# In each pair of attention matmuls, the block for the next head's maxima comes before the score

## What was changed

Within each pair of the group, the wait for a maxima bank and the maxima matmul of the next head now come before the score's wait and matmul. The last head, which has no next one, keeps its order. Banks, semaphores and their counts stay as they are.

```diff
             for q in range(QC):
-                self.scores(pe, H, kt, q)
                 if T < NH:
                     at = slot(QC * kt + q)
                     self.bank_free(pe, H, at)
                     self.maxima(self.m_ps[m_bank(H, at)], T, (kt + LEAD) % KT, q)
+                self.scores(pe, H, kt, q)
                 if beside:
                     beside(QC * (kt - G * u) + q)
```

## The computation

```python
q, k, v = (proj(w_q), proj(w_k), proj(w_v))            # [b, 16, 2048, 32]
scores = jnp.einsum('bhqd,bhkd->bhqk', q, k) * SCALE
probs = jax.nn.softmax(scores, axis=-1)
attn = jnp.einsum('bhqk,bhkd->bhqd', probs, v)
...
x = x + 0.5 * ffn(layernorm(x))
x = x + attention(layernorm(x))
x = x + 0.5 * ffn(layernorm(x))
```

## Where the time went without the edit

| what | value |
|---|---|
| time, median of 3 | 2971.15 us (2968.48 to 2972.31) |
| the profiled execution | 2973.73 us |
| its span | 2971.9 us |
| TensorE (PE) busy | 2902.3 us, 98% |
| VectorE (DVE) busy | 2038.9 us, 69% |
| ScalarE (ACT) busy | 1596.2 us, 54% |
| GpSimd (POOL) busy | 1382.4 us, 47% |
| mean granted TensorE clock | 0.993 of full |

### Its profile

How to read it: one execution, slowest core, us unless ns; L and a number is a source line. 1 busy time by engine, 2 the same in 40 slices (tenths; PEclk the granted TensorE clock), 3 DMA queues, 4 the chain that set the end, 5 groups by cost and what they waited for, 6 DMA issues and landing times. The chain is left out here.

```text
span 2971.9 us, 38475 instructions
## 1 busy us (share of the span) xinstructions
PE 2902.3 (98%) x14528; PEld 1940.8 (65%) x14528; DVE 2038.9 (69%) x3036; ACT 1596.2 (54%) x2847; POOL 1382.4 (47%) x522
## 2 busy tenths in 40 slices
PE   7999998999999999999999999999999989999999
PEld 6888886887755555555555555555555458887887
DVE  5555555777788787878787888788888445555553
ACT  5444433332276666666666666666666644333333
POOL 0000000000089898988898988888888720000000
PEclk9999999999999999999999999999999999999999
DMA  4110112565398999898999898989898872222210
GB/s 184 30 56 29 29 34 79 185 197 169 123 224 199 226 202 231 200 234 198 228 204 229 202 232 201 228 203 231 203 228 208 212 209 57 57 57 57 57 29 29
DMA packets 189274, 459.97 MB, mean 155 GB/s; under 512 B 90272, under 2 KB 91296, under 8 KB 148768
## 3 DMA queue, kind: packets, MB, share of 16 engines
q0 software_dynamic: 36720, 267.40, 39.1%
q1 hardware_dynamic: 152368, 190.11, 22.4%
HBM read 121.91 MB, written 67.63 MB: 64 GB/s over the span
## 5 line engine op out<-in xcount | busy, mean ns | idle before, releaser
L918 DVE TENSOR_REDUCE att_row_max<-bank 128x1 f32<-128x512 f32 x2048 | 1255.3, 681 | 313.8 <-PE bank L989 313.7
L973 ACT ACTIVATE att_p<-bank 128x512 f32<-128x512 f32 x2048 | 1035.6, 629 | 411.9 <-PE bank L985 404.8
L874 POOL TENSOR_TENSOR att_acc<-att_acc,att_p 128x2048 f32<-128x2048 f32 x217 | 1063.4, 4901 | 34.3 <-ACT att_p L973 29.7
L985 PE MATMUL bank<-att_q,att_k 98*128 98x512 f32 x2048 | 849.6, 416 | 14.0 <-ACT att_p L973 9.2
L989 PE MATMUL bank<-att_k,att_q 96*128 96x512 f32 x2048 | 809.7, 397 | 11.0 <-DVE att_row_max L918 11.0
L985 PEld LDWEIGHTS bank<-att_q,att_k 98*128 98x128 f32 x2048 | 384.6, 188 | 391.4 <-issue 202.7
L1016 PE MATMUL bank<-att_p,att_v 128*32 128x512 f32 x4096 | 495.1, 600 | 0.0
L563 ACT ACTIVATE ffn_hid<-bank,up_s 128x512 f32<-128x512 f32 x256 | 176.1, 688 | 534.2 <-PE bank L591 519.8
L516 DVE TENSOR_TENSOR ffn_hid_lo<-ffn_hid,ffn_hid_hi 128x512 fp32r<-128x512 f32 x256 | 174.6, 687 | 376.5 <-ACT ffn_hid_hi L566 376.4
L989 PEld LDWEIGHTS bank<-att_k,att_q 96*128 96x128 f32 x2048 | 389.9, 190 | 61.7 <-DVE att_row_max L918 13.3
L591 PE MATMUL bank<-hi,ffn_up_w 128*128 128x512 f32 x1024 | 402.0, 393 | 3.8 <-DVE lo L189 3.8
(11 more groups left out here) (111 smaller groups left out, 2225.6 us busy)
## 6 DMA issues: line engine op xcount, KB each, us to landing
att_dma_acc<-att_p POOLq DMA_DIRECT2D x225, 1024.0 KB, 8.9
att_dma_acc<-att_dma_acc POOLq DMA_DIRECT2D x30, 1024.0 KB, 12.2
x<-x_after_ffn SPq DMA_DIRECT2D x16, 1024.0 KB, 7.5
att_q<-q_hi SPq DMA_DIRECT2D x64, 256.0 KB, 4.1
att_k<-k_hi SPq DMA_DIRECT2D x64, 256.0 KB, 10.1
x_after_ffn<-x_out SPq DMA_DIRECT2D x8, 1024.0 KB, 9.6
q_hi<-qkv_o_hi SPq DMA_DIRECT2D x32, 256.0 KB, 2.0
q_lo<-qkv_o_lo SPq DMA_DIRECT2D x32, 256.0 KB, 2.3
```

Of the source, the lines that this page charges most:

```text
L874: self.nc.gpsimd.tensor_tensor(self.acc[H % 2][:], a[:], self.prob[kt % PR][:], ALU.add).then_inc(self.summed, 1)
L918: self.nc.vector.tensor_reduce(self.row_max[odd][:, qt, q:q + 1], m[:], axis=AX.X, op=ALU.max).then_inc(self.m_read, 1)
L973: self.nc.scalar.activation(self.prob[kt % PR][:, q * CH:(q + 1) * CH], self.s_ps[(UNITS * H + kt * QC + q) % SR][:], ACT.Exp, scale=SCALE ...
L985: self.nc.tensor.matmul(self.s_ps[i % SR][:], self.k_st[H % NB][0:KM, kt * P:(kt + 1) * P], self.q_st[H % NB][0:KM, q * CH:(q + 1) * CH], ...
```

## Expected

The prediction took TensorE as the bound: with no matmul added or removed, only waits could move, and these were expected to stay within a few microseconds. It gave 2971 us, range 2963 to 2981 us, with 0.70 for within 0.2%.

## On the chip

Change in run time: -0.33%.

| kernel | median | executions | range |
|---|---|---|---|
| before | 2972.14 us | 7 | 2968.48 to 2974.15 us |
| changed | 2960.48 us | 7 | 2957.61 to 2968.06 us |

The ratio is 0.9967, with a 95% interval of 0.9956 to 0.9978: the change is worth 0.33%, or 9.8 us of 2972 (6.5 to 13.1 us). This ratio is estimated over all executions; the two medians differ by 11.7 us. The forecast was "no change".

The account below looks back on a forecast made before the run.

Parts of the forecast that it names:

- No term changes sign: Plain group: VectorE's 0.39 us slack stays; the fifth exponential and eighth score both come about 0.23 us later, so no wait appears or vanishes.
- the reckoning for a plain group: VectorE's fourth reduction ends at 3.21 us, the eighth maxima matmul starts at 3.60 us; both move 0.23 us forward, slack stays 0.39 us.
- the pause of 0.30 us behind ScalarE's copy in the second group of a head: TensorE's 0.53 us between starts instead of 0.23 stays before a score; 32 such places (about 10 us) stay within a few microseconds.
- The way to the slower side: Exponentials ending 0.33 us later feed GpSimd's additions late, holding ScalarE in one group per head: 11 us, 2982 us; slower chance 0.17.
- idle time as all there was to win: TensorE is busy nearly all the time; its score matmuls had only 14.0 us of idle time before them, 9.2 us from ScalarE.

## Afterwards

### Why the prediction was wrong

The prediction said 2971 us, no change; measured were 2960.48 us against 2972.14 us, 0.33% less. Its range of 2963 to 2981 us lay too high as well.

**The main cause**, which the prediction did not have at all, is the transposition of the maxima that stands behind the last pair in the seventh of the eight groups of each head. It needs a bank that VectorE frees with the fifth reduction of the group, and a short extra reduction of VectorE puts that one back by 0.13 us. With the maxima matmul last in the pair, TensorE arrives 0.18 us too early; with the score last, that matmul fills the time. The group fell from 6.10 to 5.91 us in each of 30 heads, 30 x 0.19 = 5.7 us. With the new order in this group alone, the kernel took 4.8 us less (2.1 to 7.4 us). With the old order kept and only VectorE's short reduction done earlier, the group fell to 5.97 us and the kernel took 3.9 us less (1.2 to 6.5 us). With both, the group took 5.92 us, no less than with the new order alone. So the new order hides a wait for VectorE, which is about six tenths of the gain. Moving the transposition between the two value products instead brought nothing (ratio 1.0007, 0.9998 to 1.0016): it was free of the wait there, but cost 0.32 us in that place.

**The step that failed** is "No term changes sign": slack that stays inside a plain group was taken as slack everywhere, and waits at the ends of the special groups were put at nothing. The prediction compared the start of the last matmuls of a plain group with the times their banks come free, and beside it looked only at the copy in the second group. For two instructions that swap places, what precedes the pair and what follows it see a difference: the first of the pair moves up 0.34 us against what goes before, the last one puts 0.23 us between the maxima matmul and whatever comes next. It did not ask in which groups something follows that waits for one of the two engines, or precedes them on one. The fifth group is the second such place: ScalarE first copies the softmax sums, and its first exponential starts 0.77 us into the group in either order. Before, the score had come at once and its exponential would have started at 0.62 us as in other groups, so the copy cost 0.15 us; now the score comes 0.34 us later, the exponentials of other groups start at 0.85 us, and the copy costs nothing. That group fell from 5.88 to 5.79 us, which over 30 heads would be 2.9 us. With the new order there alone the group did fall to 5.80 us, but the whole kernel measured a ratio of 1.0000 (0.9991 to 1.0009), so this share rests on the trace, and no run took the copy away to test its cause.

**Right** was the reckoning for a plain group: VectorE's slack before the eighth maxima matmul was to stay at 0.39 us. In the changed kernel the first reduction starts 0.53 us into the group, the fourth ends at 0.53 + 4 x 0.61 = 2.97 us, and the matmul starts at 3.37 us: 0.40 us. On ScalarE's side the eighth score went from 3.39 to 3.62 us and the fifth exponential from 2.54 to 2.78 us (starts, medians), both about 0.23 us later as forecast. The six other groups gained only 0.04 us per head together, and with the new order in these alone the kernel measured a ratio of 0.9993 (0.9984 to 1.0002).

**Right** also was that the pause of 0.30 us behind ScalarE's copy in the second group of a head would stay. It is 0.53 us between starts in both orders, and the group takes 6.25 and 6.24 us: there the copy comes in the middle of the group, where both orders look alike.

**The way to the slower side**, exponentials late for GpSimd's additions, did not show: GpSimd is busy for 1382.7 us against 1382.4 us, and the groups that would have waited did not grow. The exponentials of a group end 0.23 us later, at 4.88 against 4.65 us (medians), and not the 0.33 us that this path was reckoned with. Its 2982 us also lay outside the prediction's own range.

**The reading that misled** was that of idle time as all there was to win. The 14.0 us of idle time ahead of the scores did not hold the wait before the transposition, which stood in the idle time of its weight load (12.2 us in 30 gaps, against 0.3 us in the changed kernel), for a matmul's recorded 0.40 us covers a distance between starts of 0.23 us, and so also most of a 0.41 us one. The stretch from 1000 to 2300 us, in the kernel before and then in the changed one, shows the same for the whole (columns: PE busy and number of its instructions, then the other engines, clock, DMA share, GB/s):

```profile
1000.00:2300.00 1300.00, 1295.78 (x7233) 708.02 (x7231) 1053.50 (x1807) 880.58 (x1753) 1139.64 (x426) 1.00 0.93 215
```

```profile
1000.00:2300.00 1300.00, 1296.66 (x7295) 728.78 (x7288) 1058.36 (x1815) 885.15 (x1761) 1144.95 (x427) 1.00 0.93 217
```

TensorE is busy for 99.7% in both, and yet 62 more matmuls fit in. The Trainium skill states in Perfetto Trace Analysis, section Identifying the Most-Contended Engine, that matmul busy share is not a good measure of how close a kernel is to the roofline, because pipelined instructions look smaller in the trace. These two rows agree that it is no good measure; what hid the wait here is that a record of 0.40 us is longer than the 0.23 us between two starts.

**Open** are the 4 us in the last head, which has no pairs, by which the profiled executions differ beside this. From the first to the last score of its last group the kernel before took 7.20 us and the changed one 3.25 us. Single executions of the experiments took 3.25 us in three cases (new order in the seventh group alone, in the fifth alone, everywhere with the earlier reduction) and 5.9 to 6.7 us in the three others. The kernel with the new order in the fifth group alone had the short form in its profile and no gain in its median, so the median gain was not traced to it.

### What to carry to other kernels

When two neighbouring instructions of the bounding engine swap places, reckon the ends of the pair and not its inside: find the groups in which the instruction behind the last pair waits for an engine that one of the two feeds, and those in which the engine has other work when the first pair starts. Compare distances between the starts of matmuls with the usual distance (0.23 us here); a wait of 0.18 us showed there, and in the idle time ahead of the weight load, but not in that of the matmuls. A wait of that size is worth its length only as often as it comes, here 30 times, and it can be removed from either side: later demand by reordering TensorE, or earlier supply by moving a short instruction of VectorE to where that engine idles.

### What was not expected of the hardware

A transposition of 128x16 adds 0.11 us when it stands between a score matmul and the value products, but 0.32 us between two value products, each four matmuls side by side on 32 columns (1.20 us between their starts instead of 0.88). What in the engine makes the difference was not tried.
